# Scale and shift as columns, own tiles ahead of foreign keys and values, in an adaLN attention and mixture-of-experts block on 8 cores

### What does this kernel compute?

```python
mod = (_silu(c) @ wmod).reshape(2, 6, 1, -1)
sa, ca, ga, sb, cb, gb = (mod[:, i] for i in range(6))
ga = (2 * (ga >= 0) - 1) * jnp.maximum(jnp.abs(ga), 0.25)      # gb alike
h = _layernorm(x) * (1 + ca) + sa                              # x: (2, 1024, 256)
x = x + ga * attention(h)
h = _layernorm(x) * (1 + cb) + sb
x = x + gb * moe(h)                                            # 8 experts, top 2, inner size 176

def attention(h):                                              # 16 heads of 128, one shared key and value head
    xn = _layernorm(h) * g_norm                                # a second norm, directly on the first one's output
    q = xn @ Wq
    k, v = split(xn @ Wkv)
    q, k = 4 * _l2norm(16 * q), 4 * _l2norm(k)
    out = softmax(q @ k.T) @ v
    return _layernorm(out @ Wout) * g_out
```

### What does the change do?

Scale and shift of the first norm are computed as columns (one value per partition, `cs`), and are applied while the transposed tile is copied out of PSUM. The second norm is taken apart. For own tiles its mean is a product with a matrix of 1/256 (`me`) that is subtracted from the transposed tile; for foreign tiles the shift loses its mean (`sm`) and the key and value weights are centred (`wm`). Its variance comes from squares of the transposed tile and one-column matmuls (`vr`) and enters the keys' root, the values' scale and the epsilon of the queries' root. The tiles now come in units (0), (1), (2, 3), (4, 5), (6, 7), and each has its own key root. The loads stand in another order, and three small ones are one. Own tiles come first; the scores of step 0 stand ahead of keys, values and variances of units 3 and 4 (`PE_FIRST`, step 0 and 1). In the loop, jobs may stand between the scores and the weighted values of a step, and on ScalarE between its two exponentials (`*_MID`); the waits for parts of queries and keys are finer; some matmuls on zeros stand ahead and early (`zero`).

```diff
-SHIFT, SCALE, GATE = 0, 1, 2
+GATE1, SHIFT2, SCALE2, GATE2 = range(4)
...
-PE_START = ["mods", "modh", "mod1", "mod2", "xt0", "kv0", "qp00", "qp01", "xt1", "xt2", "qt00", "kv1", "xt3", "qt01", "kv2", "kt0", "kv3"]
-ACT_START = ["modh", "mod1", "mod2", "xt0", "kv0", "qp00", "n1", "qp01", "n2",
-             "xt1", "n3", "xt2", "qt00", "kv1", "xt3", "qt01", "kv2", "kt0", "kv3"]
-DVE_START = ["st3", ">a1", "<b0", "n0", "<a1", "first1", "first2", "first3", ">b1", ">k0", "vl0", "<b1",
-             "<k0", "ks0", "qs00", "qs01", "qt00", "vl1", "qt01", "kt0", "vl2", "vl3", ">k1", "<k1",
-             "ks1", "ks2", "ks3"]
-PE_AT = {0: ["kt1", "kt2"], 1: ["kt3", "qp10"], 2: ["qp11"], 4: ["qt10"], 5: ["qt11"]}
...
+FIRST_TILES = (0, 1, 2, 4, 6)
+UNITS = ((0,), (1,), (2, 3), (4, 5), (6, 7))
+POOL_ORDER = ["a0", "a1", "q00", "a2", "k0", "q01", "k1", "k2", "q10", "k3", "k4", "q11", "q20", "q21", "q30", "q31", "c0", "d0", "c1", "d1"]
+ROOTS = [name for name in POOL_ORDER if name[0] != "q"]
+POOL_ROOTS = [name for name in POOL_ORDER if name[0] == "q"]
+WIDEST = 4
+
+
+PE_START = ["zeroa5", "cs", "xt0", "zerob1", "xt1", "me0", "wm", "me1", "sm", "qp00", "vr0", "vr1", "qp01", "xt2", "kv0", "kv1", "kv2", "qt00",
+            "vr2", "kt0", "qp10", "mod1", "qt01", "xt3", "xt4"]
+PE_FIRST = ["kv3", "vr3", "kt1", "kv4", "vr4", "kt2", "qp11"]
+PE_MID = {1: ["kt3", "kt4", "mod2"], 7: ["qp20", "qp21"], 9: ["z00"], 10: ["z01", "wo00", "wo01"], 11: ["qt20", "wo02"], 14: ["qp30", "qp31"],
+          18: ["wo10"], 19: ["z11"], 21: ["wo13"], 26: ["z20"], 27: ["ht0", "wo20", "lg0"], 28: ["z21"], 29: ["wo21"], 30: ["wo22"]}
+PE_AT = {2: ["qt10"], 3: ["qt11"], 11: ["wo03", "qt21"], 17: ["qt30", "z10"], 19: ["wo11", "wo12"], 21: ["qt31"], 30: ["up0", "wo23"],
+         32: ["z30", "z31", "wo30", "wo31", "up1", "wo32", "wo33", "up2", "at00", "up3", "at01", "down00", "down01", "ht1", "at02", "lg1", "up4", "up5", "down02", "up6", "at10", "up7", "at11", "down10", "at12", "down11", "down12"]}
+
+ACT_START = ["gw", "xt0", "xt1", "xg0", "sq0", "sq1", "xg1", "qp00", "za2", "xt2", "kv0", "sq2", "kv1", "qp01", "kv2", "za3", "vh0", "qt00", "kt0",
+             "za4", "qp10", "mod1", "qt01", "xt3", "vh1", "sq3", "xt4", "vh2", "sq4", "kt1", "kv3", "kv4"]
+ACT_MID = {0: ["kt2"], 3: ["qt10"], 4: ["qt11"], 7: ["qp20"], 9: ["oc0"], 11: ["qt20"], 12: ["qt21"], 15: ["qp30", "qp31"], 17: ["oc1"], 25: ["oc2"],
+           28: ["ex0"]}
+ACT_AT = {0: ["vh3", "vh4", "qp11", "kt3", "kt4"], 1: ["mod2"], 7: ["qp21"], 17: ["qt30"], 22: ["qt31"], 26: ["ht0"]}
+ACT_END = ["oc3", "silu0", "silu1", "silu2", "at00", "at01", "silu3", "ht1", "ex1", "at02", "silu4", "silu5", "silu6", "at10", "silu7", "at11",
+           "at12"]
+
+DVE_START = ["zo0", "cs", "zo1", "me0", "st2", ">a1", "me1", "<a1", "st3", "vr0", "sm", "vr1", "st4", "ws", ">a2", "qs00", ">k0", "<a2", "<k0",
+             "ks0", "kt0", ">k1", ">k2", "qt00", "qs01", "<k1", "vl0", "qt01", "<k2", "ks1", "ks2", "vl1", "vl2", "qs10", ">k3", "kt1", "<k3", ">k4",
+             "ks3", "kt2", "<k4", "ks4", "vl3", "vl4", "kt3", "kt4"]
+DVE_MID = {1: ["qs11"], 5: ["qt11"], 6: ["rows"], 11: ["wo03"], 18: ["z11"], 21: ["wo12", "wo13", ">c0"], 22: ["<c0"], 23: ["x0"], 25: ["<d0"],
+           26: ["m0", "z20"], 27: ["rw0"], 31: ["wo23"]}
+DVE_AT = {2: ["qt10"], 8: ["qs20", "qs21"], 9: ["z00", "z01"], 10: ["wo00", "wo01", "qt20", "wo02"], 13: ["qt21"], 15: ["qs30", "qs31"],
+          16: ["qt30"], 17: ["z10", "wo10"], 19: ["wo11"], 21: ["qt31"], 24: [">d0"], 26: ["lg0"], 27: ["z21", "wo20"], 28: ["wo21"], 30: ["wo22"]}
...
-            sp.dma_start(condT[:, :], cond).then_inc(dma_cond, 16)
+            def load_wq(i):
+                sp.dma_start(wq_sb[:, i, :, :].rearrange("p k f -> p (k f)"), wq[i, :, :]).then_inc(dma_wq[i], 16)
+
+            sp.dma_start(small[:, :], consts).then_inc(dma_small, 16)
+            load_x(0)
             load_mod(0)
-            for p in range(PAIRS):
-                load_x(p)
+            sp.dma_start(wkv_sb[:, :, :].rearrange("p k f -> p (k f)"), wkv).then_inc(dma_wkv, 16)
+            load_wq(0)
+            load_x(1)
+            load_wq(1)
+            load_x(2)
+            load_x(3)
             load_mod(1)
-            sp.dma_start(small[:, :], consts).then_inc(dma_small, 16)
-            sp.dma_start(gnorm[:, :], g_norm).then_inc(dma_small, 16)
             load_mod(2)
-            sp.dma_start(wq_sb[:, 0, :, :].rearrange("p k f -> p (k f)"), wq[0, :, :]).then_inc(dma_wq[0], 16)
-            sp.dma_start(wkv_sb[:, :, :].rearrange("p k f -> p (k f)"), wkv).then_inc(dma_wkv, 16)
-            sp.dma_start(wq_sb[:, 1, :, :].rearrange("p k f -> p (k f)"), wq[1, :, :]).then_inc(dma_wq[1], 16)
-            sp.dma_start(router_sb[:, :, :].rearrange("p k e -> p (k e)"), router).then_inc(dma_router, 16)
...
-            def normalise(p):
-
-                n = ROOTS.index("b1")
-                act_e.wait_ge(root_done, n + 1)
-                for i in range(2):
-                    ins = nc.scalar.activation(z[:, 2 * p + i, :], z[:, 2 * p + i, :], ACT.Identity,
-                                               scale=root_r[:, n, 2 * p - 2 + i:2 * p - 1 + i], bias=root_b[:, n, 2 * p - 2 + i:2 * p - 1 + i])
-                ins.then_inc(z_normed, 1)
+            def standardise(u):
+
+                last = root_of_rows(UNITS[u][-1])[0]
+                act_e.wait_ge(root_done, ROOTS.index(last) + 1)
+                for t in UNITS[u]:
+                    name, i = root_of_rows(t)
+                    n = ROOTS.index(name)
+                    ins = nc.scalar.activation(z[:, t, :], x_rest[:, t - TILES, :], ACT.Identity,
+                                               scale=root_r[:, n, i:i + 1], bias=root_b[:, n, i:i + 1])
+                ins.then_inc(z_ready[u], 1)
+
+            def scale_wkv():
+                act_e.wait_ge(dma_wkv, 16)
+                for k in range(KC):
+                    ins = nc.scalar.activation(wkv_sb[:, k, :], wkv_sb[:, k, :], ACT.Copy, scale=gnorm[:, k:k + 1])
+                ins.then_inc(wkv_scaled, 1)
+
+            def own_scaled(t):
+                act_e.wait_ge(free(f"me{t}"), nth(f"me{t}"))
+                for k in range(KC):
+                    ins = nc.scalar.activation(xg[:, k, span_of(t)], xT[:, k, span_of(t)], ACT.Copy, scale=gnorm[:, k:k + 1])
+                ins.then_inc(xg_ready[t], 1)
+
+            def squares(u):
+
+                if u < TILES:
+                    act_e.wait_ge(free(f"me{u}"), nth(f"me{u}"))
+                else:
+                    act_e.wait_ge(free(f"xt{u}"), nth(f"xt{u}"))
+                nc.scalar.activation(x_sq[:, :, span_of(u)], xT[:, :, span_of(u)], ACT.Square).then_inc(x_squared[u], 1)
+
...
                 if kind == "xt":
 
-                    p = int(job[2])
+                    u = int(job[2])
+                    w = len(UNITS[u]) * P
                     act_e.wait_ge(ready(job), nth(job))
+                    if u == 0:
+                        act_e.wait_ge(free("cs"), nth("cs"))
+                    if u == TILES:
+                        act_e.wait_ge(free("sm"), nth("sm"))
                     for k in range(KC):
-                        ins = nc.scalar.activation(xT[:, k, 2 * P * p:2 * P * (p + 1)], place(job)[:, 2 * P * k:2 * P * (k + 1)],
-                                                   ACT.Copy, scale=gnorm[:, k:k + 1])
+                        ins = nc.scalar.activation(xT[:, k, span_of(u)], place(job)[:, w * k:w * (k + 1)], ACT.Identity,
+                                                   scale=columns[:, KC + k:KC + k + 1],
+                                                   bias=columns[:, k:k + 1] if u < TILES else shift_c[:, k:k + 1])
                     ins.then_inc(free(job), 1)
...
+            def attend(t):
+
+                src = pS[t % 2][:, :, :]
+                act_e.wait_ge(scores_ready, t + 1)
+                if t >= 3:
+
+                    act_e.wait_ge(pv_done, t - 2)
+                nc.scalar.activation(phi[:, t % 3, :].rearrange("p (c n) -> p c n", c=CH), src, ACT.Exp, scale=16.0).then_inc(phi_ready, 1)
+                for job in ACT_MID.get(t, []):
+                    other(job)
+                if t >= 3:
+
+                    act_e.wait_ge(psum_added, added(t - 3))
+                nc.scalar.activation(p32[:, t % 3, :].rearrange("p (c n) -> p c n", c=CH), src, ACT.Exp, scale=16.0).then_inc(p32_ready, 1)
...
             def root_begin(name):
 
-                n, w = ROOTS.index(name), root_width(name)
+                n, (at, w) = ROOTS.index(name), rows_of_root(name)
                 if name[0] == "k":
-                    for job in (["kv0"], ["kv1", "kv2", "kv3"])[int(name[1])]:
-                        dve.wait_ge(half(job), nth_half(job))
-                    src = k_ss[:, 0, :] if name == "k0" else k_ss[:, 1:PAIRS, :].rearrange("p a b -> p (a b)")
-                    eps = EPS_K
...
-            def first_norm(p):
-
-                for i in range(2):
```

(238 more changed lines are left out.)

265 lines of the change are left out of this document (116 added, 149 removed), and 4 rows, old and new, of the table JOB_BANKS.

### What did one profiled run look like?

The page is one execution under the profiler, slowest core; times in us unless marked ns, Lnnn a source line. Parts: engine busy times, 40 slices in busy tenths (PEclk is TensorE's granted clock), DMA queues, the critical chain, the costliest instruction groups (busy, mean ns, idle before and its releaser), DMA issues.

```text
span 215.0 us, 2402 instructions; the slowest of 8 cores (211.3 to 215.0 us)
## 1 busy us (share of the span) xinstructions
PE 189.1 (88%) x790; PEld 141.5 (66%) x790; DVE 144.8 (67%) x295; ACT 103.4 (48%) x208; POOL 32.1 (15%) x65
## 2 busy tenths in 40 slices
PE   0657918977999999999999999999999979999994
PEld 0424416855668866788875788887887657677773
DVE  1499963257079994989950968998979957763321
ACT  2003337654676948646358617648364350235130
POOL 0103064020282006300005400002000000110000
PEclk9999965896999999999999969999999999999999
DMA  4988930000499100000000000000000000000000
GB/s 81 287 267 211 376 136 0 2 0 3 128 279 340 62 0 0 0 0 0 3 0 3 0 0 5 0 0 0 0 3 0 0 0 0 2 0 3 24 0 24
DMA packets 4556, 12.03 MB, mean 56 GB/s; under 512 B 832, under 2 KB 2368, under 8 KB 4416
## 3 DMA queue, kind: packets, MB, share of 16 engines
q1 hardware_dynamic: 4544, 11.88, 17.7%
HBM read 11.61 MB, written 0.26 MB: 55 GB/s over the span
## 4 chain that ended last, share of the span: by engine, by line
PE 69%; DVE 15%; ACT 7%; DMA 3%; POOL 2%; issue 2%; SPq 0%; ACTq 0%; POOLq 0%
PE pS L911 18%; PE pO L932 17%; PE pS L881 9%; PE pY L846 5%; PE pO L892 4%; PE pY L838 3%; DMA x_own<-in_x 3%; DVE stats L512 3%; PE pY L825 2%; PE pX L825 2%; DVE plo L757 2%; POOL root_y L334 2%; ACT q_squares L416 2%; DVE z L561 2%; ACT p L449 2%
## 5 line engine op out<-in xcount | busy, mean ns | idle before, releaser
L911 PE MATMUL pS<-qT,kT 128*128 128x512 f32 x192 | 55.6, 427 | 2.5 <-DVE kT L579 1.3
L757 DVE TENSOR_TENSOR plo<-p,phi 128x1024 fp32r<-128x1024 f32 x32 | 39.1, 1223 | 18.9 <-ACT p L449 18.6
L911 PEld LDWEIGHTS pS<-qT,kT 128*128 128x128 f32 x192 | 36.0, 193 | 13.6 <-ACT p L449 2.9
L445 ACT ACTIVATE phi<-pS 128x1024 fp32r<-128x1024 f32 x32 | 33.2, 1038 | 12.7 <-PE pS L911 12.7
L932 PE MATMUL pO<-phi,v 128*128 128x512 f32 x128 | 35.6, 401 | 0.0
L449 ACT ACTIVATE p<-pS 128x1024 f32<-128x1024 f32 x32 | 33.2, 1038 | 0.0
L765 DVE TENSOR_TENSOR psums<-psums,p 128x1024 f32<-128x1024 f32 x24 | 29.2, 1218 | 0.0
L932 PEld LDWEIGHTS pO<-phi,v 128*128 128x128 f32 x128 | 24.8, 194 | 5.6
L334 POOL TENSOR_TENSOR root_y<-root_v,pool_c 128x1 f32<-128x1 f32 (+2 forms) x10 | 9.2, 920 | 99.6 <-DVE root_v L540 99.6
L932 PE MATMUL pO<-plo,v 128*128 128x512 f32 x64 | 20.1, 396 | 1.1 <-DVE plo L757 1.1
L881 PE MATMUL pS<-w_sb,hT 128*128 128x352 f32 x64 | 20.1, 459 | 0.0
(11 more groups left out here) (166 smaller groups left out, 234.4 us busy)
## 6 DMA issues: line engine op xcount, KB each, us to landing
w_sb<-in_w SPq DMA_DIRECT2D x4, 704.0 KB, 9.4
wq_sb<-in_wq SPq DMA_DIRECT2D x4, 512.0 KB, 10.9
wout_sb<-in_wout SPq DMA_DIRECT2D x4, 512.0 KB, 12.2
wmod_sb<-in_wmod SPq DMA_DIRECT2D x3, 512.0 KB, 9.4
w_sb<-in_w SPq DMA_DIRECT2D x1, 1408.0 KB, 13.9
x_rest<-in_x SPq DMA_DIRECT2D x3, 256.0 KB, 7.6
x_own<-in_x SPq DMA_DIRECT2D x1, 256.0 KB, 6.5
wkv_sb<-in_wkv SPq DMA_DIRECT2D x1, 256.0 KB, 9.8
```

Of the source, the lines that this page charges most:

```text
L445: nc.scalar.activation(phi[:, t % 3, :].rearrange("p (c n) -> p c n", c=CH), src, ACT.Exp, scale=16.0).then_inc(phi_ready, 1)
L757: nc.vector.tensor_tensor(plo[:, t % 2, :], p32[:, t % 3, :], phi[:, t % 3, :], ALU.subtract).then_inc(plo_ready, 1)
L911: mm = pe.matmul(pS[t % 2][:, c, :], kT[:, a, j * P:(j + 1) * P], qT[:, g % 2, m, c * BANK:(c + 1) * BANK], start=(s == 0), stop=(s == 2))
```

### How fast was the old version?

| | before |
|---|---|
| median time, us | 218.56 |
| runs, us | 216.84 to 233.27 |
| the profiled execution's own time, us | 216.8 |
| its span on the slowest core, us | 215.0 |
| TensorE (PE) busy | 189.1 us, 88% |
| VectorE (DVE) busy | 144.8 us, 67% |
| ScalarE (ACT) busy | 103.4 us, 48% |
| GpSimd (POOL) busy | 32.1 us, 15% |
| mean granted TensorE clock, that core | 0.960 |

### What happened to the run time?

| | before | after |
|---|---|---|
| time, us | 219.00 (216.84 to 219.54) | 198.19 (197.71 to 200.03) |
| the profiled execution's own time, us | 216.8 | 197.9 |
| its span, slowest core / median core, us | 215.0 / 214.1 | 196.1 / 195.6 |
| TensorE busy, us | 189.1 (88%) | 190.8 (97%), 8.6 of it on zeros |
| first scores at, us | 43.60 | 29.37 |

The account below looks back on a forecast made before the run. The prediction counted TensorE's time: idle minus 5, work removed or faster minus 11.5, work added plus 10.8, small gaps minus 1.5, summing to minus 7, somewhat more against a possibly high median; hence 210 us, between 204 and 216.

Parts of the forecast that it names:

- The start of the scores: Ahead of the attention loop: the first scores, at 43.60 us before, were estimated to start at 26 to 30 us.
- Most of this shift is given back: First loop steps: foreign keys, values and variances then stand there, where TensorE is full, so most of the earlier start is lost.
- The gaps inside the steps: Inside loop steps: jobs moved between scores and values on TensorE save 1.5 us of the small gaps.
- Idle time: TensorE over the first five 10 us stretches: 19.1 us idle becomes about 14, minus 5, as weights and rows must land.
- the added part: TensorE: some 38 one-column matmuls, 9.1 us, and means of weights and own rows, 1.7 us: plus 10.8 us.
- the removed part: TensorE: scale and shift rows removed, and work at the low clock run faster: minus 11.5 us together.
- The first scores' 2.96 us: First scores in the kernel before: their 2.96 us was listed under work at the low clock, within the minus 11.5 us.
- The way to the other side: First steps: ScalarE and VectorE hold them back 8 us more, one-column matmuls at low clock; ends at 219 us; no separate chance.

### Why was the prediction too cautious?

The forecast was faster, 210 us in a range of 204 to 216; measured were 198.2 us. The direction and the start of the scores were right, the size was not: the gain is some 20 us instead of 8.6.

**What made the kernel faster.** The main cause is that TensorE, which sets the time, hardly waits or runs at the lower clock any more, and most of this comes from where its jobs stand. In the profiled executions the span fell from 215.0 to 196.1 us, by 18.9. With three matters of order undone together (the matmuls on zeros taken out, the first scores put behind all foreign keys and values, the jobs inside the later steps put behind them) the span was 211.0 us. So 14.9 of the 18.9 us were gone, and columns, matmul means, units and the order of loads kept only 4.0 (5.2 on the median core). One by one, taking out the zeros cost 4.5 us, the late scores 3.6 us, and the jobs put behind the steps 6.6 us. The last two are measured behind the last transpose of foreign rows; their spans were 5.1 and 7.5 us longer, but weights that landed late account for 1.5 and 0.9 of that. These are costs in the changed kernel. Whether the early scores and the filled steps would be worth as much in the kernel before, with its longer chain of norms, was not tried, and for the zeros it is not so: they took 1.1 us off its span.

**The start of the scores: right.** They were expected at 26 to 30 us and came at 29.37, against 43.60 before.

**"Most of this shift is given back": wrong, and the step that failed.** The prediction let foreign keys, values and variances lengthen the loop behind the first scores. That work is there, but the loop with it took 128.8 us against 132.7 before, because its waits (5.8 us, now 0.6) and its stretches at the lower clock (mean 0.97, now 1.00) went at the same time. The 14.2 us at the start were kept whole, and 3.9 were added. The filled steps are what paid for it. With those jobs behind their steps the part from the first scores to the end took 173.4 us, against 171.4 in the kernel before and 166.7 in the changed one.

By the prediction's own sum, minus 7.2 us against the 18.9 of the spans, 11.7 us are missing: 5.5 are idle time and 6.2 work, as the next three points show.

**The gaps inside the steps: by factor the most undersized term.** The prediction gave 1.5 us for jobs placed between scores and values. Put back behind the steps they cost 6.6 us. Wait rows count such gaps too low: between two steps of that kernel TensorE stood for 0.50 us and the row named 0.33, and 2.6 of the 6.6 us show up as longer busy time for the same work. Moving only the query projections back cost 1.1 us (read from six of the cores), so the rest lies with sums, copies and output projections.

**Idle time: mis-sized.** The sum had minus 6.5 us (5 at the start, 1.5 in the steps). TensorE's time without useful work went from 25.9 us to 13.9 (5.3 idle and 8.6 on zeros), minus 12.0, or 5.5 more than the sum had.

**Work: the added part about right, the removed part too small.** The 38 one-column matmuls were put at 0.24 us each and took 0.21 (eight in 1.7 us), 8.0 together; the means of weights and rows, put at 1.7, took 1.9 from start to start. So the addition is some 9.9 us against 10.8 forecast. Busy time without zeros fell from 189.1 to 182.2 us, by 6.9, so what was removed or sped up is worth some 16.8 us and not the 11.5 that were put in. Two parts of that can be read. The same 192 score matmuls went from 55.6 to 50.2 us (before, then after):

```profile
L911 PE MATMUL pS<-qT,kT 128*128 128x512 f32 x192 | 55.6, 427 | 2.5 <-DVE kT L579 1.3
L1042 PE MATMUL pS<-qT,kT 128*128 128x512 f32 x192 | 50.2, 397 | 0.0
```

And the products for scale, shift and gate rows went from 10.2 us to 3.8 (two of 1.9). Their rows in the kernel before:

```profile
6.92 3.75 PE L787 MATMUL pO<-wmod_sb,silu_rows 128*128 128x256 f32 x8 [6.92 <-DMA wmod_sb<-in_wmod]
13.10 6.44 PE L787 MATMUL pS<-wmod_sb,silu_rows 128*128 128x512 f32 x8 [2.43 <-DMA wmod_sb<-in_wmod]
```

With matmuls on zeros ahead of them the same products took 5.9 us (1.97, 1.98 and 1.98), so more than 4 of the 10.2 us were the lower clock, and the rest of the difference is the two rows that are gone.

**One row was misread.** The first scores' 2.96 us was taken as a sign of the low clock. The row holds twelve matmuls, two steps of six, 0.25 us each. The granted clock reads 1.00 there (42 to 46 us), and with zeros in the waits of that kernel the same twelve took 2.99 us, so nothing was to be gained.

**The way to the other side did not occur.** The prediction's strongest rival had ScalarE and VectorE hold the first steps back by 8 us. From 30 to 50 us TensorE was busy all of the time, with ScalarE busy 7.06 and 8.02 of 10 us, and the one-column matmuls did not run at the low clock (0.21 us each).

**The clock is a part, not the cause.** In the kernel before, TensorE waited 5.2 us ahead of the first foreign transpose and the stretch from 30 to 40 us was granted 0.54. With zeros in the waits of that kernel the same stretch read 1.00, and the span fell only from 215.0 to 213.9 us, as the chain of the two norms still set the first scores (42.2 us): right behind its zeros TensorE waited another 0.55 us for foreign rows. Once the chain is short the same half rate stands on the path: without zeros in the changed kernel the column sums took 3.54 us instead of 1.84, and the end came 4.5 us later. The Trainium skill, "TensorE: Matmul & The Clock Gate", Part 1, "What's actually happening", says that the throttled state is the default and activity releases it, with 1.2 and 2.4 GHz as the two levels; the factor of 1.92 between the two durations agrees.

What stays open: how the rest of the 6.6 us divides among sums, copies and output projections, and how much of the 4.0 us is the shorter second norm and how much the order of loads. Neither was tried alone. Nor was the kernel before with the new order and without the new arithmetic.

### What carries over to other kernels?

When one engine is nearly full, count for each stage the time in which it does no useful work, and ask of every item of the change whether it fills such time; the order of jobs, with the zeros, was worth 14.9 of 18.9 us here on top of the new arithmetic, which kept 4.0. Work moved from ahead of a loop into it need not lengthen the loop if its own waits go at the same time (132.7 us before, 128.8 after). Before a small difference is put down to an edit, look whether it arises ahead of what the edit moved: 1.5 of 5.1 us did here. Compare the starts of rows in a disturbed and an undisturbed step before trusting busy time: waits can hide in it.

### What did the runs show of the hardware?

The column of the granted clock does not show the cold start. In the changed kernel without its zeros it reads 1.00 from 0 to 10 us, and yet the sixteen column-sum records took 3.54 us from 8.85 us on (the stretch from 10 to 20 us reads 1.00 as well), about twice the 1.84 us they take behind zeros. The kernel before says the same: its first eight records of 256 columns took 3.75 us from 6.92 us on, where the column reads 1.00, and 1.97 us with zeros ahead of them. The Trainium skill, "TensorE: Matmul & The Clock Gate", Part 1, "Seeing it yourself", warns that clock events in traces of this chip have been observed to be unreliable, and asks to cross-check the throttled time against a model of its cost; here the durations and the column disagree too.

The clock also fell inside the loop of the kernel before, with TensorE busy. Timeline and stretches of 2 us of that kernel:

```profile
121.80 1.92 PE L838 MATMUL pY<-ones,psums 128*128 128x1 f32 x16
123.58 2.17 PE L911 MATMUL pS<-qT,kT 128*128 128x512 f32 x6
...
128.00 0.60 PE L831 MATMUL pX<-small,qn 128*128 128x128 f32 x4
...
122.00:124.00 2.00, 2.00 (x18) 1.96 (x18) 2.00 (x3) 2.00 (x3) 0.00 (x0) 1.00 0.00 0
124.00:126.00 2.00, 2.00 (x8) 1.52 (x7) 1.97 (x5) 0.15 (x1) 0.00 (x0) 0.61 0.00 0
126.00:128.00 2.00, 2.00 (x6) 1.52 (x5) 1.11 (x1) 0.00 (x0) 0.00 (x0) 0.53 0.00 0
```

Right behind sixteen one-column records on end (L838, 1.92 us) the grant is 0.61 and 0.53 at 2.00 us busy of 2.00, and scores and values of that step take 4.42 us, from 123.58 to 128.00, instead of 2.72 in an undisturbed one (67.03 to 69.75 us in the changed kernel). It is the same in the kernel before with zeros at its start: 0.58 and 0.57 behind the sums of its first group. But it does not follow every such run: behind the sums of the first group (88.99 us, 1.92 us) the core shown kept 1.00. The changed kernel splits these sums into two runs of eight with a step's matmuls between them in the first three groups, and shows no such fall (mean clock 0.998 to 1.000 on its eight cores). In its last group the two runs stand on end again (158.01 to 159.71 us), and the clock stays at 1.00. So what brings the fall stays open; the split was not tested by itself.
